# Graph kernel, sum layers: the chunk of the last nodes first and 565 columns wide, the short store of the result on ScalarE

## The diff under test

The loop over chunks begins with the last chunk, in all three layers. That chunk has static column addresses now and a second half of 245 columns (320 + 245 = 565, the nodes that there are behind column 2560). Its `z` is copied in two pieces, and columns 565 to 640 of `z` keep what stood there. Where the first chunk of a later layer reads the groups of the layer before, it reads them in the order in which they were made. The store of the 53 rows is issued by ScalarE.

```diff
                         if last:
                             sp.dma_start(out[0:FULL * P, :]..., xN[:, 0:FULL, :]).then_inc(x_out, 16)
-                            sp.dma_start(out[FULL * P:N, :], xN[0:REST, FULL, :]).then_inc(x_out, 16)
                             sp.wait_ge(x_out, 32)
...
                     def _(act):
-                        if not last:
+                        if last:
+                            act.wait_ge(x_new, 1)
+                            nc.scalar.dma_start(out[FULL * P:N, :], xN[0:REST, FULL, :]).then_inc(x_out, 16)
+                        else:
                             square_and_root(act, hN, vN, st, norm)
...
+            ORDER = [NG - 1] + list(range(NG - 1))
+            SHORT = N - (NG - 1) * CHUNK - HW
...
                             pe.wait_ge(S["z_ready"], n + 1)
-                            for b in range(NB):
-                                if isinstance(c, int) and b % GB == 0:
+                            short = isinstance(c, int)
+                            order = [g * GB + k for g in (ORDER if l and short else range(NG)) for k in range(GB)]
+                            for i, b in enumerate(order):
+                                if short and b % GB == 0:
                                     if l:
-                                        pe.wait_ge(S["h_next"], (l - 1) * NG + b // GB + 1)
+                                        pe.wait_ge(S["h_next"], (l - 1) * NG + i // GB + 1)
                                     else:
-                                        pe.wait_ge(S["h_split"], b // GB + 1)
+                                        pe.wait_ge(S["h_split"], i // GB + 1)
                                 for t in range(3):
                                     for h in range(2):
-                                        ins = nc.tensor.matmul(pZ[par][:, h * 512:h * 512 + HW], group(l, b // GB)[:, b % GB, t, :],
-                                                               counts[:, b, bass.ds(c * CHUNK + h * HW, HW)],
-                                                               start=(b == 0 and t == 0), stop=(b == NB - 1 and t == 2), skip_group_check=True)
-                                if before is not None and b == 2:
+                                        w_h = SHORT if short and h else HW
+                                        at = c * CHUNK + h * HW
+                                        ins = nc.tensor.matmul(pZ[par][:, h * 512:h * 512 + w_h], group(l, b // GB)[:, b % GB, t, :],
+                                                               counts[:, b, at:at + w_h] if short else counts[:, b, bass.ds(at, w_h)],
+                                                               start=(i == 0 and t == 0), stop=(i == NB - 1 and t == 2), skip_group_check=True)
+                                if before is not None and i == 2:
                                     first_product(before, n - 1)
-                                if before is not None and b == 6:
+                                if before is not None and i == 6:
                                     second_product(before, n - 1)
...
-                            aggregate(l, 0, base, l % 2, l - 1 if l else None)
+                            aggregate(l, NG - 1, base, l % 2, l - 1 if l else None)
                             with pe.Fori(0, NG // 2) as i:
-                                aggregate(l, i * 2 + 1, i * 2 + (base + 1), (l + 1) % 2, l)
-                                aggregate(l, i * 2 + 2, i * 2 + (base + 2), l % 2, l)
+                                aggregate(l, i * 2, i * 2 + (base + 1), (l + 1) % 2, l)
+                                aggregate(l, i * 2 + 1, i * 2 + (base + 2), l % 2, l)
...
-                            for c in range(NG):
-                                n = l * NG + c
+                            for i, c in enumerate(ORDER):
+                                n = l * NG + i
...
-                                nc.vector.tensor_copy(z[:, :].rearrange("p (h n) -> p h n", h=2), halves(pZ[n % 2])).then_inc(S["z_ready"], 1)
+                                if i:
+                                    nc.vector.tensor_copy(z[:, :].rearrange("p (h n) -> p h n", h=2), halves(pZ[n % 2])).then_inc(S["z_ready"], 1)
+                                else:
+                                    nc.vector.tensor_copy(z[:, 0:HW], pZ[n % 2][:, 0:HW])
+                                    nc.vector.tensor_copy(z[:, HW:HW + SHORT], pZ[n % 2][:, 512:512 + SHORT]).then_inc(S["z_ready"], 1)
```

More of the change, by code:

```diff
@@ L2148, in _ @@
                         for l in range(L):
-                            for c in range(NG):
-                                n = l * NG + c
+                            for i, c in enumerate(ORDER):
+                                n = l * NG + i
                                 dve.wait_ge(S["agg"], n + 1)
-                                if l == L - 1 and c:
-                                    dve.wait_ge(S["h_out"], c)
+                                if l == L - 1 and i:
+                                    dve.wait_ge(S["h_out"], i)
                                 elif n:
                                     dve.wait_ge(S["h_next"], n)
-                                nc.vector.tensor_copy(z[:, :].rearrange("p (h n) -> p h n", h=2), halves(pZ[n % 2])).then_inc(S["z_ready"], 1)
+                                if i:
[3 more added lines that the diff above has]
+                                    nc.vector.tensor_copy(z[:, HW:HW + SHORT], pZ[n % 2][:, 512:512 + SHORT]).then_inc(S["z_ready"], 1)
                                 dve.wait_ge(S["rows"], n + 1)
```

## The computation

```python
def _L3_gnn_ref(x, edge_index, W1, b1, gamma, beta, bn_mean, bn_var, W2, b2):
    src, dst = edge_index[0], edge_index[1]          # 53125 edges
    h = x
    for l in range(3):
        agg = jax.ops.segment_sum(h[src], dst, num_segments=3125)
        z = h + agg
        z = z @ W1[l] + b1[l]
        z = (z - bn_mean[l]) * rsqrt(bn_var[l] + BN_EPS) * gamma[l] + beta[l]
        z = relu(z)
        h = relu(z @ W2[l] + b2[l])
    return h

h = relu(_layernorm(x))
x = x + _L3_gnn_ref(h, edge_index, ...)
return x
```

## Where the time went without the edit

| | |
|---|---|
| Time, median of 3 runs | 1864.83 us (1862.16 to 1866.11) |
| Profiled execution, own time | 1865.99 us |
| Its span | 1864.2 us |
| TensorE busy | 1540.4 us (83% of the span) |
| VectorE busy | 1087.6 us (58%) |
| ScalarE busy | 466.4 us (25%) |
| Granted clock of TensorE, mean | 0.906 |
| Granted clock, 1530 to 1800 us | 1.00 |
| First and last z copy of the sum layers | 1519.91 and 1835.75 us |
| Last residual: long store issued | 1854.48 us |

### One profiled run, no edit

The page is one execution under the profiler, slowest core; times in us unless marked ns, Lnnn a source line. Parts: engine busy times, 40 slices in busy tenths (PEclk is TensorE's granted clock), DMA queues, the critical chain, the costliest instruction groups (busy, mean ns, idle before and its releaser), DMA issues. The chain is left out here.

```text
span 1864.2 us, 31658 instructions
## 1 busy us (share of the span) xinstructions
PE 1540.4 (83%) x11033; PEld 1222.3 (66%) x11033; DVE 1087.6 (58%) x2663; ACT 466.4 (25%) x1055; POOL 444.5 (24%) x464
## 2 busy tenths in 40 slices
PE   4699999999999504999699969980899189999994
PEld 3466666666666403899699959970566167777773
DVE  8588888888888541778477748867222451111101
ACT  3144444444433002100200020003666201111100
POOL 5477777777777000000000000000000000000000
PEclk9799999999999555999799979995899699999997
DMA  7644444444443030000000000001000200000002
GB/s 261 147 119 121 119 126 123 119 120 120 119 119 96 6 106 6 1 2 1 5 1 1 1 4 1 1 22 52 0 0 0 71 14 0 1 1 0 1 0 69
DMA packets 82047, 96.79 MB, mean 52 GB/s; under 512 B 15205, under 2 KB 70870, under 8 KB 81510
## 3 DMA queue, kind: packets, MB, share of 16 engines
q1 hardware_dynamic: 68118, 66.79, 12.2%
q0 software_dynamic: 13344, 27.57, 7.2%
q10 hardware_dynamic: 432, 0.50, 0.1%
HBM read 75.97 MB, written 11.46 MB: 47 GB/s over the span
## 5 line engine op out<-in xcount | busy, mean ns | idle before, releaser
L390 POOL DMA_INDIRECT e_q<-q_table,src_i x417 | 419.7, 1006 | 163.3 <-issue 145.7
L1460 DVE SCALAR_TENSOR_TENSOR g_acc<-g_acc,g_al,counts 128x640 f32<-128x640 f32 x375 | 325.0, 883 | 99.2 <-PE g_ps L1536 87.9
L1536 PE MATMUL g_ps<-g_val,g_acc 128*128 128x129 f32 x2500 | 286.5, 277 | 4.0 <-ACT g_val L1411 1.9
L1536 PEld LDWEIGHTS g_ps<-g_val,g_acc 128*128 128x128 f32 x2500 | 284.7, 194 | 4.7 <-ACT g_val L1411 4.3
L2076 PE MATMUL i_pZ<-counts,i_first 128*128 (+1 forms) x1500 | 208.4, 300 | 0.3 <-DVE i_cols L2134 0.3
L835 PE MATMUL e_pC<-e_koh,e_loh 128*128 128x448 bf16 x834 | 178.0, 338 | 23.1 <-DVE e_koh L630 20.1
L2076 PEld LDWEIGHTS i_pZ<-counts,i_first 128*128 128x128 bf16 x1500 | 147.3, 98 | 59.1 <-issue 1.5
L630 DVE TENSOR_SCALAR e_koh<-e_iota,e_key 128x800 bf16<-128x800 f16 x417 | 171.8, 439 | 0.2 <-PE e_pC L835 0.2
L653 DVE CUSTOM_DVE_ANT_0 e_z<-e_z,e_a,e_lin 128x128 f32<-128x128 f32 x417 | 125.6, 349 | 67.0 <-ACT e_z L491 66.9
L835 PEld LDWEIGHTS e_pC<-e_koh,e_loh 128*128 128x128 bf16 x834 | 75.6, 98 | 121.9 <-DVE e_koh L630 44.2
L480 ACT ACTIVATE e_found<-e_pC 128x448 bf16<-128x448 f32 (+1 forms) x278 | 124.8, 503 | 102.0 <-PE e_pC L835 102.0
(11 more groups left out here) (310 smaller groups left out, 1614.0 us busy)
## 6 DMA issues: line engine op xcount, KB each, us to landing
e_eT<-in_edge_T SPq DMA_DIRECT2D x139, 192.0 KB
counts<-counts SPq DMA_DIRECT2D x3, 2400.0 KB, 16.4
e_drow<-in_dst_jp SPq DMA_DIRECT2D x139, 48.0 KB
e_q<-q_table,src_i POOLq DMA_INDIRECT x417
x_dram<-r_x SPq DMA_DIRECT2D x3, 1600.0 KB
e_kwin<-k_table SPq DMA_DIRECT2D x139, 16.1 KB
k_table<-counts SPq DMA_DIRECT2D x5, 322.5 KB, 9.7
out_x<-r_x SPq DMA_DIRECT2D x1, 1536.0 KB
```

The source lines that it names most:

```text
L390: nc.gpsimd.indirect_dma_start(out=q_rows[:, g % RING, k, :], out_offset=None, in_=table, in_offset=bass.IndirectOffsetOnAxis(ap=ids[:, g, ...
L1460: nc.vector.scalar_tensor_tensor(ring[:, n % SLOT, :], r[:, c % 2, :], C[:, b:b + 1], counts[:, b, c * CHUNK:(c + 1) * CHUNK], ALU.max, AL ...
L1536: ins = nc.tensor.matmul(pO[c % 2][:, at(k, WD):at(k, WD) + WD], ring[:, n % SLOT, k * P:(k + 1) * P], val[:, b, :], start=(b == 0 and k i ...
```

## Measured

New time over old: 0.9962, so close to no change.

The change takes 1860.56 us (median of 10 runs, 1856.25 to 1863.08) where the kernel before, run beside it, takes 1867.06 us (10 runs). The ratio is 0.9962, 95% interval 0.9952 to 0.9972, that is 5.2 to 9.0 us less, 6.5 us by the two medians. The profiled execution took 1860.35 us, its span 1858.6 us against 1864.2 us.

The account below looks back on a forecast made before the run. The prediction took TensorE to pace the sum layers, with VectorE's splits pacing layer 0's first chunk. Its terms, 4.8 + 0.5 + 0.3 = 5.6 us, gave 1859.2 us, range 1856.0 to 1862.3.

Parts of the forecast that it names:

- TensorE sets the pace in layers 1 and 2, so the saved columns come off the end: Sum layers 1 and 2: no TensorE wait at a layer's start, so 75 narrower matmuls each give 4.8 us together.
- A term of 2.4 us a layer: Narrow chunk of each layer: 75 matmuls at about 104 ns instead of 136, 32 ns less each.
- the chain of about 5 us: Start of layers 1 and 2: making the last group is covered by 78 matmuls, over 9 us, so no wait.
- A weight load of 98 ns stays hidden behind a 245-column matmul: Narrow chunk on TensorE: a 98 ns load is just under the matmul's 104 ns, so spacing falls with the columns.
- the rival of the prediction: Spacing stays near 130 ns, each matmul awaiting its load: matmuls give 1 us, about 1863.8 us; within 0.2% had chance 0.17.
- Layer 0 goes at the pace of VectorE's splits, so only the last group gains, 0.5 us: Layer 0's first chunk: VectorE's splits pace it, so only the last group's 15 narrow matmuls gain, 32 ns each.
- The store is worth 0.3 us: End of kernel: starting the 26.5 KB store earlier adds the same bytes to one DMA engine; 0.3 us, 1.5 at best.
- their 4.8: Layers 1 and 2: the forecast gain in us, 2.4 us a layer given whole.
- their 0.8: Layer 0 and the store: the forecast gains of 0.5 us and 0.3 us taken together.

## Afterwards

### Why the prediction was right, and where a size was off

The prediction was 5.6 us less, to 1859.2 us, counted from 1864.83 us, the median of three runs. Ten runs of each kernel, side by side, gave 1867.06 and 1860.56 us, 6.5 us less (interval 5.2 to 9.0), and between the two profiled executions the span fell by 5.6 us. The main cause of the gain is the width: 75 matmuls a layer with 245 columns instead of 320, on TensorE, which sets the pace of layers 1 and 2; these two layers give 4.6 of the 6.0 us that the traces account for. With all of the change but the width the ratio was 0.9996 (0.9987 to 1.0005); with the width and the store put back on SyncE it was 0.9974 (0.9963 to 0.9984).

**TensorE sets the pace in layers 1 and 2, so the saved columns come off the end.** Right. A term of 2.4 us a layer was forecast from the spacing of weight loads, and 2.30 us was measured in each of the two (22.56 to 20.26 us between z copies), 31 ns a matmul instead of 32. The forecast had 78 matmuls, over 9 us, to cover the chain of about 5 us that makes the last group of the layer before. A wait for that group did not appear: TensorE's waits in the sum layers lie in layer 0 and behind the last chunk alone.

**A weight load of 98 ns stays hidden behind a 245-column matmul.** Right, but the reason given was not the one that holds. The load was compared with the matmul's 104 ns, as if a load had to fit into one spacing. With the second half cut to 120 columns (the sums of the last 125 nodes left out) the chunk fell by another 3.83 us, and 78 loads in a row stood 94 ns apart on average, (7.37 - 0.098) / 77, though each lasts 98 ns. With 136 ns for the spacing of the wide half that leaves 53 ns for the narrow one. The recorded loads overlap, so their duration is no floor for the spacing here, and the rival of the prediction, a spacing that stays near 130 ns because each matmul waits for its own load, did not come.

The Trainium skill, "TensorE: Matmul & The Clock Gate", section "Back-to-back issue gap", gives N / 2.4 + 2.5 ns for an isolated matmul at full clock, and for a sustained stream of load and matmul pairs about 81 ns at 128 columns. By the first, 320, 245 and 120 columns take 136, 105 and 53 ns, and these traces agree, though every matmul here has its own load. By the second the spacing at 120 columns would be near 81 ns, an estimate from that page, and these traces, with 53 ns in a stream that alternates with 320 columns, do not agree.

**Layer 0 goes at the pace of VectorE's splits, so only the last group gains, 0.5 us.** This step failed, by a small amount: 0.97 us was measured (22.23 to 21.26 us, from the small copy of the parameters, with which layer 0 begins, to the first z copy). In the kernel before TensorE did not wait for a single split: its 168 first matmuls of that stretch stand in one unbroken row of 24.32 us.

```profile
1497.92 24.32 PE L2076 MATMUL i_pZ<-counts,i_first 128*128 128x320 bf16 x168 [0.27 <-DVE i_cols L2134]
```

It had idled for 43 us, and its granted clock was 0.56 between 1498 and 1501 us, mostly the lower level of 1.2 GHz, and 1.00 behind that, 2.4 GHz. In the windows of the kernel before (us, PE busy with its matmuls, PEld, clock, DMA share, GB/s) this shows as half the matmuls in the first 3 us:

```profile
1498.00:1501.00 3.00, 3.00 (x13) 1.75 (x14) 0.56 0.00 0
1501.00:1504.00 3.00, 3.00 (x24) 2.15 (x22) 1.00 0.03 5
```

So TensorE began at about half speed, fell behind VectorE and stayed there. The narrower matmuls let it catch up until it met VectorE, where it now waits 0.43 and 0.49 us. From the end of the last split to the z copy it took 4.93 us before (1514.98 to 1519.91) and 3.96 us after (1515.35 to 1519.31). Of these 0.97 us the last group's 15 matmuls are 15 x 31 ns = 0.46, as forecast; the other 0.5 us is the lag behind VectorE that is gone. That the waits cap the gain is shown by the half of 120 columns: three waits of 3.7 us in all, and only 0.79 us more gained in this layer where the others gained 3.83.

How far TensorE lags goes with the clock at its start. In the execution with the short store left out, whose layer 0 is the change's own, the clock stayed at the lower level up to 1502 us, about 6 us of matmuls:

```profile
1495.94 0.18 DVE L2140 COPY i_cols<-i_pT 128x18 f32<-128x18 f32 x1 [2.54 <-PE i_pT L2051]
1496.17 23.54 PE L2082 MATMUL i_pZ<-counts,i_first 128*128 128x320 bf16 x168 [0.27 <-DVE i_cols L2140]
...
1517.38 0.49 DVE L2165 COPY i_z<-i_pZ 128x320 f32<-128x320 f32 x1 [2.83 <-PE i_pZ L2082]
```

```profile
1496.00:1499.00 3.00, 2.83 (x13) 1.81 (x14) 0.50 0.00 0
1499.00:1502.00 3.00, 3.00 (x14) 1.93 (x13) 0.50 0.03 5
1502.00:1505.00 3.00, 3.00 (x27) 2.39 (x25) 0.99 0.00 0
```

There TensorE did not wait for a split once, and the first z copy came 21.44 us behind the small copy, where the change took 21.26 with two waits. So with the change, which of the two engines sets the pace of layer 0 differs from one execution to the next. That the low clock is what puts TensorE behind is read from such rows, and was not tried by itself.

**The store is worth 0.3 us, since the short store is bound to one DMA engine, which carries its share of the long store as well.** Right in size and in mechanism: from the issue of the long store to the end 9.72 us became 9.28, and with the short store back on SyncE it was 9.66. Left out altogether (the last 53 rows not written) it was 8.24 us: of the 1.48 us that the short store cost, the early start saved 0.44 and left 1.04. Started early on its own queue it was through before 1853.0 us, over 5 us before the end, and still cost the 1.04 us: what came last then were 43 packets of the long store, at 20 GB/s and 6.5% of the 16 engines' time, as one busy engine gives. Before, the last were 53 packets at 6.1%. The short store's bytes on that engine moved from behind the long store's share to in front of it. Why 0.44 us came off by this, and not nothing, is not shown; which engine it was is not seen in these traces.

The Trainium skill, "DMA: Bandwidth & Descriptors", section "Why a DMA increments its semaphore by 16 and not by 1", says that a transfer is shared over the largest number of engines up to 16 that divides the slowest dimension on both sides. For 53 rows that is one; the rate of the tail agrees.

**What the sum leaves open.** From the traces: 0.97 + 2.30 + 2.30 + 0.44 = 6.0 us, inside the interval of 5.2 to 9.0. That the forecast of 5.6 came so near is in part luck: the two full layers gave 0.2 us less than their 4.8, layer 0 and the store together 0.6 more than their 0.8. The start of the sum layers, in front of which nothing was changed, lay between 1495.9 and 1499.8 us in the six profiled executions. Such a spread of 3.9 us is over half the gain, so single times tell little here, and stretches inside one stage, which repeat to about 0.2 us, tell most.

### What to carry to other kernels

Where one engine runs without a gap and the trace shows no wait at the seams, work cut from it can be priced as spacing times count, and the spacing is to be taken from a long row of instructions (its duration divided by the count), not from the mean duration of one. Where two engines run at nearly the same pace, look at which of them waits in the trace before saying which one sets it: equal paces don't tell. A small transfer on one DMA engine that also serves a large one costs time there whether it goes last (1.48 us here) or early (1.04 us): on a queue of its own it ended early, and the large one's share on that engine ended late. A small store in another shape, over more engines, was not tried.

### What the runs showed of the hardware

- Weight loads that last 98 ns each followed each other at 94 ns on average, and by the difference at about 53 ns in front of 120-column matmuls. A duration in the trace is then not the time an instruction takes from the stream.
- Per column the cost was 0.41 ns both from 320 to 245 and from 245 to 120 columns, with bf16 operands at a granted clock of 1.00.
- The issue of the 26.5 KB store took 3.44 us on SyncE right behind the long store, and 0.51 us on ScalarE; but from the issue of the long store to the end it took only 0.4 us less.
- 26.5 KB on one DMA engine, issued 0.01 us after a store of 1536 KB, were written in under 4 us and made the end of the long store 1.04 us later (9.28 against 8.24 us from its issue to the end).
